# The second graph layer loads its lane one-hots instead of building them, and multiplies six of seven bins as high and low pairs

### Which function is being tuned?

```python
def layer0(h, w, a, src, dst):                      # scores of all edges, softmax over src, sum over dst
    e = leaky_relu(concat(h[src], h[dst]) @ w, 0.2) @ a
    exp_e = exp(e)
    att = exp_e / segment_sum(exp_e, src)[src]
    return segment_sum(h[src] * att, dst)

def layer1(x, src, tgt, W, A_left, A_right, W_res): # 4 heads of 32 channels
    H = (x @ W).reshape(n, 4, 32).transpose(1, 0, 2)
    s = leaky_relu(einsum('hnd,hd->hn', H, A_left)[:, src] + einsum('hnd,hd->hn', H, A_right)[:, tgt], 0.2)
    s = exp(s - max(s))
    alpha = s / (segment_sum(s, src)[src] + 1e-8)
    return elu(segment_sum(alpha * H[tgt], src) + x @ W_res)

x = layernorm(x + layer0(x, ...))
x = layernorm(x + layer1(x, ...))
```

### What was edited?

The scores keep two buffers of seven bins by two blocks of the lane one-hot, and ScalarE's queue stores each one to a new DRAM tensor `lane_rows`. A buffer is written again only when its store has landed and TensorE has read it. Layer 1 loads 224 KB of these one-hots per step into four buffers; GpSimd widens six bins into one of three buffers once the row one-hots of that turn are made, ScalarE widens the seventh bin. VectorE no longer builds lane one-hots in layer 1. `SPLIT` goes from 3 to 6, `take_low` works on the step before, the gathers run two steps ahead instead of one, and the sum of the low parts (`add_low`) moves from GpSimd to VectorE. Several small tiles share memory with others.

```diff
 def score_edges(...):
-        ohs = sb("lane_onehot", [P, LANES, GX, P], BF16)          # LANES = 3
+        ohs = sb("lane_onehot", [P, LANES, GX, 2, P], BF16)       # LANES = 2
...
-            return [(o, 7 * g) for o in range(2 if pair < PAIRS - 1 else 1) for g in range(7)]
+            return [(o, 7 * g) for g in range(7) for o in range(2 if pair < PAIRS - 1 else 1)]
...
                 def lane_hot(pair, i):
-                    c = pair * DEN + i
+                    group = lane_group(pair, i)
                     o, b0 = den_items(pair)[i]
-                    if c >= LANES:
-                        dve.wait_ge(s["added"], c - LANES + 1)
+                    if o == 0 and group >= LANES:
+                        dve.wait_ge(s["added"], items_through(group - LANES))
+                        dve.wait_ge(k.lanes_stored[group % LANES], 16 * (group // LANES))
...
+                def store_lanes(pair, g):
+                    group, nw = pair * 7 + g, (2 if pair < PAIRS - 1 else 1)
+                    act.wait_ge(s["lane_hot"], items_through(group))
+                    act.dma_start(lane_rows[GX * g:GX * g + GX, :, 2 * pair:2 * pair + nw, :].rearrange("b p n l -> p b n l"),
+                                  ohs[:, group % LANES, :, 0:nw, :]).then_inc(k.lanes_stored[group % LANES], 16)
...
                     if 1 <= r <= R:
                         positive(r - 1)
+                    for pair, g in groups_due(r - 1):
+                        store_lanes(pair, g)
 def layer1(...):
-    NB, PER, AHEAD = NBK, NBK // GX, 9
+    NB, PER, AHEAD, LOADS = NBK, NBK // GX, 10, 4
-    SPLIT, F32R = 3, mybir.dt.float32r
+    SPLIT, EARLY, WIDE, F32R = 6, 6, 3, mybir.dt.float32r
...
+                def load_lanes(t):
+                    b, g = divmod(t, PER)
+                    if t >= LOADS:
+                        sp.wait_ge(s["lane_wide"], t - LOADS + 1)
+                        sp.wait_ge(s["late_wide"], t - LOADS + 1)
+                    sp.dma_start(lane[:, t % LOADS], lane_rows[b, :, GX * g:GX * g + GX, :]).then_inc(arrived[t % LOADS], 16)
...
                 def weigh(t):
                     if t >= 2:
-                        dve.wait_ge(s["added"], t - 1)
+                        dve.wait_ge(s["low"], t - 1)
...
-                def find_lanes(t):
-                    b, g = divmod(t, PER)
-                    dve.wait_ge(s["staged"], b + 1)
-                    if t >= 2:
-                        dve.wait_ge(s["lane_wide"], t - 1)
-                    compare_lanes(nc, k, lane[:, t % 2], win[:, b % 2, g * GX:(g + 1) * GX, :]).then_inc(s["lane"], 1)
+                def add_low(b):
+                    dve.wait_ge(s["taken"], b + 1)
+                    nc.vector.tensor_tensor(S[:, b, :], S[:, b, :], acc[:, b % 2, CW:CW + C], ALU.add)
+                    nc.vector.tensor_tensor(den4[:, b, :], den4[:, b, :], acc[:, b % 2, CW + C:2 * CW], ALU.add).then_inc(s["summed"], 1)
...
-                    if 0 <= t + 1 < R:
-                        find_lanes(t + 1)
+                    if t >= 1:
+                        take_low(t - 1)
+                    if t >= PER and t % PER == 5:
+                        add_low(t // PER - 1)
...
+                def widen(t):
+                    pool.wait_ge(arrived[t % LOADS], 16 * (t // LOADS + 1))
+                    if t >= WIDE:
+                        pool.wait_ge(s["added"], t - WIDE + 1)
+                    pool.wait_ge(s["hot"], min(t + AHEAD, R - 1) + 1)
+                    nc.gpsimd.tensor_copy(lane_wide[:, t % WIDE, 0:EARLY], lane[:, t % LOADS, 0:EARLY]).then_inc(s["lane_wide"], 1)
...
                 def gather(t):
                     if t >= 2:
+                        pe.wait_ge(s["messages"], t - 1)
                         pe.wait_ge(s["last_message"], t - 1)
...
-                    if 0 <= t + 1 < R:
-                        gather(t + 1)
+                    if 0 <= t + 2 < R:
+                        gather(t + 2)
...
-                def widen(t):
-                    act.wait_ge(s["lane"], t + 1)
-                    nc.scalar.copy(lane_wide[:, t % 2], lane[:, t % 2]).then_inc(s["lane_wide"], 1)
+                def widen_late(t):
+                    act.wait_ge(arrived[t % LOADS], 16 * (t // LOADS + 1))
+                    if t >= WIDE:
+                        act.wait_ge(s["added"], t - WIDE + 1)
+                    nc.scalar.copy(lane_wide[:, t % WIDE, EARLY:GX], lane[:, t % LOADS, EARLY:GX]).then_inc(s["late_wide"], 1)
```

More of the change, by code:

```diff
@@ L93 @@
 LOADS_1, AHEAD_1 = 3, 5
+LANES = 2
 R_BYTES = 4 * P
@@ L484, in _, with score_edges @@
                         take_high(n + 1)
-def score_edges(nc, k, PQ, rows, e0, den_out, flag, edges):
+def score_edges(nc, k, PQ, rows, lane_rows, X, e0, den_out, flag, edges):
     NB, PER = NBK, 13
     R = PAIRS * PER
-    HOTS, EARLY, RING, LANES = 3, 3, 4, 3
+    HOTS, EARLY, RING = 3, 3, 4
     F32R = mybir.dt.float32r
@@ L533, in score_edges, with rest_of @@
         cps = nps[:, 511:512]
+        def rest_of(pair):
+            first, nw = min(2 * pair + 2, NB), (2 if pair < PAIRS - 1 else 1)
+            return e0[:, first:first + nw, 0:NB]
         def bytes_of(r):
@@ L537, in bytes_of @@
             at = step % 2 * 4 * R_BYTES
-            chunk = got[:, step // 2 % 2, at:at + w * R_BYTES] if step < PER - 1 else last_got[:]
+            chunk = got[:, step // 2 % 2, at:at + w * R_BYTES] if step < PER - 1 else last_got
             return chunk.rearrange("p (b a n l) -> p b a n l", a=2, n=2, l=P)
@@ L556, in den_items, with lane_group, items_through, groups_due @@
         def den_items(pair):
-            return [(o, 7 * g) for o in range(2 if pair < PAIRS - 1 else 1) for g in range(7)]
+            return [(o, 7 * g) for g in range(7) for o in range(2 if pair < PAIRS - 1 else 1)]
+        def lane_group(pair, i):
+            return pair * 7 + (i // 2 if pair < PAIRS - 1 else i)
+        def items_through(group):
+            pair, g = divmod(group, 7)
+            return pair * DEN + (2 * g + 2 if pair < PAIRS - 1 else g + 1)
+        def groups_due(r):
+            return [(pair, g) for pair in range(PAIRS) for g in range(7)
+                    if slots(pair)[1][2 * g + 1 if pair < PAIRS - 1 else g] == r]
         DEN = 14
@@ L596, in _ @@
                         sp.wait_ge(s["hot"], last_group_step(pair - 1, 6) + 1)
-                    load_score_rows(sp, k, rows, pair, 6, 1, last_got[:], last_loaded)
+                    load_score_rows(sp, k, rows, pair, 6, 1, last_got, last_loaded)
             @block.vector
@@ L625, in take_rest @@
                         dve.wait_ge(s["parts"], pair)
-                    nc.vector.tensor_tensor(rest[:, 0:nw], e0[:, n0:n0 + nw, 0:NB], ep[:, pair % 2, 0:nw, :, 0], ALU.subtract
+                    nc.vector.tensor_tensor(rest_of(pair), e0[:, n0:n0 + nw, 0:NB], ep[:, pair % 2, 0:nw, :, 0], ALU.subtract
                                             ).then_inc(s["part_rest"], 1)
@@ L649, in has_edge @@
                     rows = halves[h].stop - halves[h].start
-                    return ohs[:].rearrange("p h i l -> p (h i l)")[:, 0:rows * NB].rearrange("p (a b) -> p a b", b=NB)
+                    return ohs[:].rearrange("p h i o l -> p (h i o l)")[:, 0:rows * NB].rearrange("p (a b) -> p a b", b=NB)
                 def find_edges(h):
@@ L686, in _ @@
                             lane_hot(pair, i)
+                dve.wait_ge(s["hot"], R)
+                nc.vector.memset(X[:, NB, :], 0.0)
                 dve.wait_ge(s["closed"], 1)
@@ L739, in add @@
                         at = 3 * (b0 + b)
-                        ins = nc.tensor.matmul(nps[:, at:at + 3], ohs[:, c % LANES, b, :], ep[:, pair % 2, o, b0 + b, :],
+                        ins = nc.tensor.matmul(nps[:, at:at + 3], ohs[:, lane_group(pair, i) % LANES, b, o, :], ep[:, pair % 2, o, b0 + b, :],
                                                start=False, stop=False, skip_group_check=True)
@@ L753, in _ @@
                         pe.wait_ge(s["flagged"], 1)
-                        nc.tensor.matmul(nps[:, 0:3 * NB], k.ident_b[:], zeros[:], start=True, stop=False).then_inc(s["opened"], 1)
+                        nc.tensor.matmul(nps[:, 0:3 * NB], k.ident_b[:], zero[:].to_broadcast([P, 3 * NB]), start=True, stop=False).then_inc(s["opened"], 1)
                     pair, step = divmod(r - 2, PER)
@@ L761, in _ @@
                         turn(pair)
-                nc.tensor.matmul(nps[:, 0:3 * NB], k.ident_b[:], zeros[:], start=False, stop=True).then_inc(s["closed"], 1)
+                nc.tensor.matmul(nps[:, 0:3 * NB], k.ident_b[:], zero[:].to_broadcast([P, 3 * NB]), start=False, stop=True).then_inc(s["closed"], 1)
             @block.scalar
@@ L797, in exponent @@
                     act.wait_ge(s["turned"], pair + 1)
+                    if pair >= 1:
+                        act.wait_ge(s["parts"], pair)
                     for o in range(2 if pair < PAIRS - 1 else 1):
@@ L816, in take_middle @@
```

(80 more changed lines are left out.)

48 lines of the change are left out of this document (24 added, 24 removed).

### What does the profiler show before the change?

How to read it: one execution, slowest core, us unless ns; L and a number is a source line. 1 busy time by engine, 2 the same in 40 slices (tenths; PEclk the granted TensorE clock), 3 DMA queues, 4 the chain that set the end, 5 groups by cost and what they waited for, 6 DMA issues and landing times. The chain is left out here.

```text
span 3219.4 us, 102142 instructions
## 1 busy us (share of the span) xinstructions
PE 3000.2 (93%) x39729; PEld 2737.5 (85%) x39729; DVE 3066.8 (95%) x4928; ACT 2636.4 (82%) x6946; POOL 339.2 (11%) x543
## 2 busy tenths in 40 slices
PE   5777699999999999699999999989999999999996
PEld 4666578777787778699999999979999999999994
DVE  8999889999999999899999999989999999999997
ACT  6989888888888887688888888877888888888887
POOL 0000000000000000122222222210111111111110
PEclk9999999999999999799999999999999999999998
DMA  2000022222222222233333333324444444444441
GB/s 67 13 14 12 14 98 93 94 90 90 92 94 89 93 89 69 72 100 102 100 101 100 100 102 100 101 68 165 161 163 162 162 162 162 163 162 162 162 156 41
DMA packets 173829, 333.09 MB, mean 103 GB/s; under 512 B 54876, under 2 KB 109616, under 8 KB 173264
## 3 DMA queue, kind: packets, MB, share of 16 engines
q1 hardware_dynamic: 170996, 323.30, 31.8%
q10 hardware_dynamic: 2348, 3.20, 0.4%
HBM read 320.77 MB, written 5.66 MB: 101 GB/s over the span
## 5 line engine op out<-in xcount | busy, mean ns | idle before, releaser
L1029 PE MATMUL l_gathered<-xp,l_src_onehot 128*128 128x128 bf16 x7203 | 467.0, 221 | 16.7 <-DVE l_src_onehot L922 11.2
L1458 PE MATMUL l_gathered<-hp,l_onehot 128*128 128x128 bf16 x7203 | 458.6, 219 | 0.0
L704 PE MATMUL sc_z<-sc_onehot,pq 128*128 128x256 f32 (+1 forms) x2450 | 419.7, 293 | 23.3 <-DVE sc_leaky L617 18.3
L1029 PEld LDWEIGHTS l_gathered<-xp,l_src_onehot 128*128 128x128 bf16 x7203 | 407.9, 99 | 32.3 <-DVE l_src_onehot L922 11.7
L617 DVE SCALAR_TENSOR_TENSOR sc_leaky<-sc_z,sc_leaky 128x1024 f32<-128x1024 f32 (+3 forms) x325 | 370.6, 1140 | 53.0 <-ACT sc_leaky L788 45.4
L847 DVE TENSOR_TENSOR l_lane<-iota_b,l_lane_pairs 128x896 bf16<-128x896 bf16 x686 | 420.0, 612 | 0.0
L1012 POOL CAST l_lane_wide<-l_lane 128x512 fp32r<-128x512 bf16 x343 | 214.7, 626 | 1908.1 <-DVE l_lane L847 1313.7
L788 ACT ACTIVATE sc_leaky<-sc_z 128x1024 f32<-128x1024 f32 (+3 forms) x325 | 309.7, 953 | 123.5 <-PE sc_z L708 120.5
L1458 PEld LDWEIGHTS l_gathered<-hp,l_onehot 128*128 128x128 bf16 x7203 | 406.2, 98 | 0.4
L708 PE MATMUL sc_z<-sc_onehot,pq 128*128 128x256 f32 (+1 forms) x2450 | 394.1, 282 | 0.0
L1472 PE MATMUL l_acc<-e,l_lane_wide 128*128 128x132 f32 x2744 | 385.9, 284 | 0.3 <-ACT e L1536 0.3
(11 more groups left out here) (253 smaller groups left out, 6254.2 us busy)
## 6 DMA issues: line engine op xcount, KB each, us to landing
rows_got<-edge_rows_wide SPq DMA_DIRECT2D x338, 448.0 KB, 3.6
l_got<-edge_rows_src SPq DMA_DIRECT2D x343, 224.0 KB, 3.1
placed<-edge_rows SPq DMA_DIRECT2D x144, 512.0 KB, 3.6
out_dram<-X SPq DMA_DIRECT2D x12, 256.0 KB
S<-edge_rows_wide SPq DMA_DIRECT2D x5, 448.0 KB, 8.0
edge_rows<-e SPq DMA_DIRECT2D x98, 6.1 KB
edge_rows_wide<-e SPq DMA_DIRECT2D x98, 12.2 KB
sc_last_rows<-edge_rows SPq DMA_DIRECT2D x24, 64.0 KB, 3.5
```

The lines of the kernel that those rows point to most:

```text
L704: nc.tensor.matmul(z[:, b, 0:nw, :], PQ[:, b0 + b, q, 0:C], hot[:, r % HOTS, b, 0, 0:nw, :], start=(b == u and q == 0), stop=False)
L1029: ins = nc.tensor.matmul(gps[:, t % 2, i * P:(i + 1) * P], hot[:, t % RING, i, :], parts[:, g * GX + i, q, :], start=(q == 0), stop=(q == 2))
L1458: ins = nc.tensor.matmul(gps[:, t % 2, i * P:(i + 1) * P], dst_hot[:, t % RING, i, :], hp[:, g * GX + i, q, 0:C], start=(q == 0), stop=(q ...
```

### How long did it take before?

| | |
|---|---|
| median of three runs | 3221.7 us (3221.6 to 3222.57) |
| profiled execution: its time, its span | 3221.2 us, 3219.4 us |
| busy over the span | TensorE 93%, VectorE 95%, ScalarE 82%, GpSimd 11% |
| middle of the scores, 420 to 1200 us | TensorE 763.59 us of 780, VectorE 735.29, ScalarE 647.95 |
| middle of layer 1, 2300 to 3000 us | TensorE 700.00 us of 700, VectorE 678.80, ScalarE 583.19, GpSimd 89.99 |
| data moved, in the same two stretches | 92 and 162 GB/s, DMA share 0.27 and 0.49 |

### What was expected?

The prediction took layer 1 as bound by TensorE, with VectorE close behind. From 3221.7 us it took 53 for layer 1 and added 22 for the scores' stores: about 3190 us, range 3145 to 3245.

### Did it help?

Run time stayed within half a per cent, down by 0.36%.

The changed kernel takes 3211.41 us (median of nine runs, 3202.44 to 3215.32) and the kernel before 3222.35 us (nine runs, 3221.6 to 3225.04). The ratio is 0.9964, with a 95% interval of 0.9955 to 0.9972: 10.9 us faster, where 32 were forecast. The profiled execution has a span of 3210.9 us, against 3219.4.

A forecast was written before the change was run, and what follows sets the result against it.

The forecast's parts named there:

- Layer 1 is bound by TensorE, and three more bins as pairs relieve it: Layer 1: TensorE is always busy; three more bins as pairs save 0.21 us a step, to 2.66 us.
- VectorE ends near 2.66 us a step, with small waits 2.72: Layer 1: VectorE loses the 0.614 us one-hot, gains larger low parts; at 2.72 us a step, 53 us less.
- lost overlap: Layer 1, VectorE's step: one instruction fewer means less overlap, counted within the sum ending near 2.66 us.
- GpSimd's cast fits: Layer 1: GpSimd's cast of 768 columns takes an estimated 0.94 us and fits in the step.
- The scores pay about 22 us: Scores: storing the lane one-hots costs 15 to 20 us in the last three pairs, some 5 for shared DMA engines.
- the shared DMA engines: Scores: sharing the DMA engines with the new stores costs some 5 us.
- The landing time: Scores: a store takes about 5 us to land, estimated from 3.6 us for loads.
- The strongest way to the other side: Small stores land late throughout: 0.3 us on each of 325 steps, 98 us, ending at 3245; chance of slower 0.25.
- Nothing else moves: Unspoken: stretches outside layer 1's steps and the scores' stores get no term in the sum.

### Why was the prediction half right: TensorE's relief came, and VectorE's work beside GpSimd and the stretches around the two stages were missed?

The kernel was forecast 32 us faster and came out 10.9 us faster. The main cause of the gain is layer 1, where TensorE multiplies six of seven bins as pairs of parts instead of three: 46.5 us from first to last weighing. With the old split of three bins put back into the changed kernel, layer 1 took 988.0 us in place of 933.4. Of the gain 24 us go to stores that land late in the last pairs of the scores (with these stores moved to earlier pairs that stretch takes 892.0 us in place of 916.1, and the kernel 3187.14), and 14 us to stretches that the forecast left out. Some 20 us more, which layer 1 could have won, are lost where a VectorE instruction runs beside GpSimd's cast.

- **Layer 1 is bound by TensorE, and three more bins as pairs relieve it.** Right. TensorE was relieved by 0.30 us a step and not 0.21: the forecast took 0.15 us for a pair bin from three of them, and six take 0.82 us. With three pairs TensorE is busy all 700 us of 700, though VectorE has only 564 to do.
- **VectorE ends near 2.66 us a step, with small waits 2.72.** In the middle of the layer, which the forecast was read from, the step is 2.74 us (a block of seven steps takes 19.2), and the stretch gained 46.5 us, against 53 forecast. But VectorE is not at 2.66 with waits, it is full, so the nearness of the step is luck. The low part (VectorE's subtraction that makes the second half of each pair) takes 1.02 us and not 0.95, and the lift (the leaky ReLU) of 84 columns, once in seven steps, 0.71 and not 0.25; together that is 0.13 us a step that the forecast lacks. Against it stand 0.06 us of waits, of which 0.02 came, and 0.04 us that the sum gave to lost overlap: without that the sum is 2.62, with the 0.13 it is 2.75, and VectorE is busy 2.73 us a step.
- **GpSimd's cast fits.** It fits in time (0.83 us against 0.94 forecast), and this is the step that failed in layer 1: only its length was looked at, not what VectorE does beside it. With the cast held back until the lift is done, one step in seven, the lift took 0.25 us again, layer 1 gained 66.5 us and the kernel took 3189.98 us, 21 us less. The Trainium skill has it in "SBUF — State Buffer", section "Who interferes with whom": a VectorE instruction with two inputs in SBUF contends with a GpSimd instruction that reads SBUF. This case's trace agrees: the lift, with both inputs in SBUF, ended 0.10 us after the cast. The weighing reads one input from PSUM and kept its 0.95 us beside the cast.
- **The scores pay about 22 us.** They paid 23.9. The place was right, the last three pairs, where a group is due every step. The parts were off, and that their sum came so close is luck: the shared DMA engines, put at 5 us, cost nothing in the first 24 pairs (852.6 us against 853.6), and the last pairs cost the whole 24 against 15 to 20. Of these, 17.1 us are VectorE's waits for stores. The landing time was put at 5 us for all; it was 3.4 us in the median, up to 6.7 us for the store that made VectorE wait longest. ScalarE issued 15 of the 21 stores of these pairs within 0.1 us of their one-hots, and one of them 3.2 us late. The other 7 us match VectorE's longer waits for ScalarE's leaky parts (9.7 us against 2.8), which the forecast didn't have.
- **The strongest way to the other side: late stores in every pair, 98 us, ending at 3245.** It didn't happen, and its sum doesn't give 3245 either: 3221.7 - 53 + 98 is 3267, so no sum stood behind the range's upper end. But it wasn't far: with two stores beside each of 21 groups in a row the scores lost 12 us within three pairs.
- **Nothing else moves.** This was an unspoken step of the sum, a term put at nothing without a reason, and it failed by 14.1 us: 4.6 at the program's start, 1.8 in the binning, 3.8 from layer 0 to layer 1, 3.9 behind layer 1. Beside the forecast it is the largest part of the missing gain; layer 1 gives 6.5 us and the scores 2. What moved the 4.6 us is known. The kernel before has a gap of 9.2 us on GpSimd between its first all-reduce over partitions and its first tensor_scalar, off the path. The changed kernel has neither tensor_scalar nor tensor_tensor on GpSimd, and a gap of 8.9 us ahead of its first iota, where VectorE waits. With one tensor_scalar back on GpSimd the iota came at 1.06 us again. The Trainium skill, "GPSIMD Engine Reference", section "Instruction dispatch", says that the first call to a freshly loaded kernel pays for a load of code, about 6 us, which no instruction of the profile shows. The gaps here are longer, 6.8 to 9.2 us, and no run shows what fills them.

What stays open: why VectorE's first instruction comes 3.7 and 3.0 us later at the start of the projection and of the last stage. All six traces of kernels built from the changed one have 5.0 to 5.5 us and 4.3 to 7.2 us of idle time there; both traces with the old program have 1.5 and 1.4. Loading of VectorE's own instructions would fit, but it wasn't tried. One thing in the traces points that way: each of these starts has a burst of three or four packets on a DMA queue of the kind `instruction`. In the six traces it comes 2.2 to 3.6 us ahead of VectorE's late first instruction, and in the two with the old program 0.3 to 0.6 us behind it. Whose instructions the packets hold isn't shown. The 1.8 us in the binning may be chance: over the traces of the changed program and its variants that stretch takes 390.2 to 392.9 us, and 391.1 before.

### What carries over to other kernels?

When two engines are nearly full, relieve both in one change, and then size the new limit with what runs beside it, on both engines: an instruction of 0.25 us grew to 0.71 beside GpSimd's cast and cost 21 us, and one wait on the free engine gave them back. A store that a buffer waits for was free here at one group per two steps, and made VectorE wait up to 3.5 us where groups came every step, so look at the ends of a stage, where the rate changes, and not at its middle. Keep a line in the sum for the start of the program and of each stage: taking the last tensor_scalar and tensor_tensor off GpSimd moved a gap of 8.9 us to the very start, where it cost 4.6 us.

### What did the runs show of the hardware that wasn't expected?

- GpSimd's cast of 768 columns and a VectorE instruction with two SBUF inputs hold each other up, and the later one pays: the lift took 0.72 us when it began 0.21 us behind the cast and 0.25 us when it began 0.08 us ahead of it. A cast that began 0.2 us behind a low part took 1.44 us in place of 0.83. Low parts that began 0.2 us before a cast ended took 1.03 us, and 0.97 with no cast beside them.
- Doubling the DMA share of the scores from 0.27 to 0.55 changed nothing in 853 us, and layer 1 ran at 0.81 with 254 GB/s; its 448 KB loads then landed after 4.8 us instead of 3.6.
- GpSimd has one gap of 6.8 to 9.2 us without a cause in the trace: ahead of its first tensor_scalar, behind an all-reduce, where the program has a tensor_scalar, and ahead of its first iota where it has none.
